# A new table of places for the operations of a fused decoder layer on one core, with five more unread products

## The chip, the cores and the metric

The kernel runs on one core of a Trainium2 chip, in one launch. The metric is the device time of an execution in microseconds (us). The core has five engines that run side by side, each through its own list of instructions in order: TensorE (PE, with the weight loads as PEld), VectorE (DVE), ScalarE (ACT), GpSimd (POOL) and SyncE (SP), which here only issues loads and stores. They wait for one another on semaphores.

## The reference

The input `x` is 64 batches of 64 positions of 128 numbers, `ctx_1024` has the same shape. Cut to what matters:

```python
x = x + attn(layernorm(x))          # a recurrence over the 64 positions
#   inp = x W_in' + b_in; gate = sigmoid(inp W_gate' + b_gate); u = inp B'
#   s_t = gate_t * tanh(s_(t-1) A' + u_t) + (1 - gate_t) * inp_t;  out = s W_out' + b_out
x = x + xattn(layernorm(x), ctx, ctx)   # mLSTM cell, 4 heads of 32
#   input and forget gates from q, k, v; cumulated log forget gates; running maximum;
#   C = (q k' / sqrt(32)) * exp(log_D - max); h = C v / max(|sum C|, exp(-max)); normalised per head
x = x + ffn(layernorm(x))           # top-1 of two experts, 128 to 512 to 128, plus a shared one
```

## The kernel before

**Three kinds of work.** The recurrence of the first sublayer is 64 steps, one after the other, over all 64 batches at once. A step `t` is a product on PE (`step_mm`, L818), a tanh on ACT (`step_th`, L622) and a gated update on DVE (`step_w`, L1093). Its inputs are prepared in eight chunks `c` of 8 positions (operations `prep_*`: statistics L1049, L1056, rstd L484 and L486 on POOL, normalisation L1061, transposes L750, products L781 and L790, `prep_c2` L1081) and added to the bank that the step accumulates in (`base_b` L801, `base_a` L808). The second kind is the attention and the statistics around it, in eight groups `g` of 16 batches and 32 positions each: groups 0 to 3 need the first 32 steps, groups 4 to 7 all 64. The third kind is the feed-forward part of the same groups, 12 tiles per group, each with three products for the first layer (`l1`, L893 to L895), a relu on ACT (L693) and one product for the second layer (`l2`, L904).

**A group** goes through `states` (POOL, L513), `out_product` (PE, L954), `x1` and its statistics (DVE), `ln1_rstd` (POOL), `q0`, `q1` (DVE, L1061), `q_turn`, `q_out`, `gates`, `gates_bias`, `softplus` (ACT), `log_sigmoid`, `rows` (PE, L989, L990), `scans` (DVE, L1219 to L1235: two running scans, L1223 and L1228, on 16 partitions), `a_cols` (PE, L998, L1000), `mask` (POOL, L577), `qk` (PE, L1012), `arg`, `decay_exp`, `c_diag` (DVE, L1249), `pv` (PE, L1024), the head normalisation (`h_*`, with `h_rstd` and `h_out` on POOL), `x2` and its statistics, `x3_0` and `x3_1` (DVE, L1061), `route` (DVE, L1306 to L1312: which expert), `x3_turn`, `x3_out`, `x3_rest` (L1168), `e1_*`, `e0` (POOL, L563), and then the feed-forward tiles. Beside the groups POOL has eight `values` (L494, the context without its means, each after a `value_means` on DVE), eight `residual_base` (L503) and three `w_lo` (L556, the low part of the first-layer weights, each after a `w_hi` on ACT). The context's share of the gates is computed apart (`ctx_copy` L1140, `ctx_gates` L983, `ctx_gates_out` L1198).

**What sets the order.** The table `PLAN` gives every operation a slot. Every engine's program runs through the slots from 0 upward and issues what stands there for it:

```python
            for n in range(SLOTS):
                for t in at("step_mm", n):
                    step(t)
                for m in at("fill", n):
                    mix_free("fill", m)
                    pe.matmul(ps_mix[:, 0:2 * P], ident[:], w_nat[:, 0:2, :].rearrange("p n d -> p (n d)"), start=True, stop=True)
```

So a slot is no time. It only sets the order on each engine; the waits on semaphores do the rest. An operation `fill` (L920) is a product of 256 columns that nobody reads; it goes into the shared PSUM bank `ps_mix`, and so it waits first (`mix_free`, L906 to L915) until the last real content of that bank has been read. Nine kinds of operations use that bank in turn.

Of the kernel before, what the change touches and what calls it, by code (L numbers as in the profile page):

```python
# [1336 lines left out]
```

## Time and profile before

| | us |
|---|---|
| median of 3 runs | 358.97 (357.42 to 358.99) |
| the profiled execution | 356.87 |
| its span | 354.6 |
| PE busy | 311.8 (88%) |
| DVE busy | 249.1 (70%) |
| ACT busy | 153.7 (43%) |
| POOL busy | 147.7 (42%) |

Busy time is the union of the instructions of an engine. An instruction that is held up while it runs counts as busy for its whole length, so a busy engine can be a waiting one. The execution's own time lies 2.27 us over the span of its instructions. The mean granted clock of TensorE was 0.95 of full speed.

### The profile page before, as it was taken

To read this page: it belongs to the slowest core of one execution; us is meant where nothing else is said; L and a number is where in the kernel's file an instruction comes from. 1 tells how busy PE (TensorE), PEld (TensorE's weight loads), DVE (VectorE), ACT (ScalarE), POOL (GpSimd) and SP (SyncE) were. 2 spreads that over 40 slices of the span, in tenths; PEclk is the share of its full clock that TensorE was granted. 3 is DMA by queue.
4 is the path that set the end of the run, shared out by engine and by line. 5 is a ranking of instruction groups with operands and counts; after the bars stand their busy time and mean duration, and the time that the engine had idled before them with its cause. 6 is when DMAs were issued, how large, how long until landed. Compare 5 with 4: busy or idle time off the path is not lost. (4 is left out here: it accounts for less than half of the span.)

```text
span 354.6 us, 6079 instructions
## 1 busy us (share of the span) xinstructions
PE 311.8 (88%) x2060; PEld 224.2 (63%) x2060; DVE 249.1 (70%) x732; ACT 153.7 (43%) x322; POOL 147.7 (42%) x146
## 2 busy tenths in 40 slices
PE   2999897937996698989988999998999899999994
PEld 1777776737785585657755656764765676665661
DVE  3567448886788998688869788669968877846101
ACT  2545341720272137345654554542544344444541
POOL 3544105571155516515453471457365156062200
PEclk9999899965997599999999999999999999999999
DMA  3761501031302000401120020320102003000002
GB/s 91 193 192 50 168 2 31 3 71 18 91 1 61 1 2 0 92 2 32 30 60 8 25 62 0 91 59 3 31 3 59 3 0 92 16 16 1 1 0 59
DMA packets 24240, 15.22 MB, mean 43 GB/s; under 512 B 2809, under 2 KB 21778, under 8 KB 24210
## 3 DMA queue, kind: packets, MB, share of 16 engines
q1 hardware_dynamic: 24210, 14.84, 16.0%
q8 instruction: 16, 0.26, 0.3%
q14 instruction: 14, 0.11, 0.1%
HBM read 12.67 MB, written 2.16 MB: 42 GB/s over the span
## 5 line engine op out<-in xcount | busy, mean ns | idle before, releaser
L904 PE MATMUL ps_l<-hid,w_sb 128*128 128x512 f32 x192 | 94.1, 599 | 0.0
L693 ACT ACTIVATE hid<-ps_l,bias_cols 128x512 f32<-128x512 f32 x96 | 65.1, 685 | 53.4 <-PE ps_l L895 45.2
L893 PE MATMUL ps_l<-x_hi,w_hi 128*128 128x512 f32 x96 | 55.1, 574 | 0.0
L904 PEld LDWEIGHTS ps_l<-hid,w_sb 128*128 128x128 f32 x192 | 34.1, 189 | 19.2 <-issue 12.5
L622 ACT ACTIVATE th<-ps_pre 128x64 f32<-128x64 f32 x64 | 14.3, 223 | 59.5 <-PE ps_pre L818 58.3
L895 PE MATMUL ps_l<-x_hi,w_lo 128*128 128x512 f32 x96 | 37.9, 394 | 0.0
L894 PE MATMUL ps_l<-x_lo,w_hi 128*128 128x512 f32 x96 | 37.7, 393 | 0.0
L1093 DVE SCALAR_TENSOR_TENSOR neg_tg<-neg_tg,th 128x64 f32<-128x64 f32 x64 | 19.9, 311 | 22.3 <-ACT th L622 21.7
L818 PEld LDWEIGHTS ps_pre<-neg_tg,a_neg 128*128 128x128 f32 x126 | 22.9, 206 | 16.3 <-DVE neg_tg L1093 13.5
L818 PE MATMUL ps_pre<-neg_tg,a_neg 128*128 128x64 f32 x126 | 25.5, 287 | 7.0 <-DVE neg_tg L1093 6.2
L484 POOL TENSOR_SCALAR var_g<-mv_g 128x4 f32<-128x4 f32 x16 | 3.4, 211 | 64.6 <-DVE mv_g L1056 64.4
L893 PEld LDWEIGHTS ps_l<-x_hi,w_hi 128*128 128x128 f32 x96 | 18.1, 189 | 11.7 <-issue 7.4
L563 POOL TENSOR_TENSOR x_hi<-x_hi 128x512 fp32r<-128x512 f32 x8 | 10.6, 1320 | 34.6 <-DVE x_lo L1171 34.6
L894 PEld LDWEIGHTS ps_l<-x_lo,w_hi 128*128 128x128 f32 x96 | 18.2, 190 | 10.1 <-issue 8.8
L513 POOL TENSOR_TENSOR s_t<-c,neg_tg 128x512 f32<-128x512 f32 x8 | 15.9, 1985 | 20.0 <-DVE neg_tg L1093 11.6
L920 PE MATMUL ps_mix<-w_nat,ident 128*128 128x256 f32 x60 | 20.0, 438 | 4.7 <-DVE ctx_gates L1198 3.7
L486 POOL TENSOR_TENSOR h_rstd<-h_ve,minus_half 128x16 f32<-128x16 f32 x8 | 23.6, 2950 | 0.7
L1249 DVE SCALAR_TENSOR_TENSOR c_diag<-ps_att,decay 64x1024 f32<-64x1024 f32 x16 | 19.5, 1219 | 3.4 <-PE ps_att L1012 2.3
L895 PEld LDWEIGHTS ps_l<-x_hi,w_lo 128*128 128x128 f32 x96 | 18.0, 188 | 4.2
L1061 DVE TENSOR_SCALAR x<-x,mv_g,rstd_g 128x128 f32<-128x128 f32 x32 | 17.9, 622 | 3.4 <-POOL rstd_g L486 3.2
L577 POOL TENSOR_TENSOR decay<-causal,a_cols 128x1024 f32<-128x1024 f32 x8 | 15.9, 1993 | 8.0 <-ACT a_cols L732 8.0
L1157 DVE TENSOR_TENSOR x<-ps_mix,x 128x512 f32<-128x512 f32 x8 | 5.4, 678 | 17.9 <-PE ps_mix L750 17.8
(176 smaller groups left out, 636.7 us busy)
## 6 DMA issues: line engine op xcount, KB each, us to landing
arg<-row_scratch SPq DMA_DIRECT2D x16, 256.0 KB, 4.0
x_tb<-in_x SPq DMA_DIRECT2D x16, 128.0 KB, 2.9
ctx_nat<-in_ctx SPq DMA_DIRECT2D x8, 256.0 KB, 3.4
x_g<-in_x SPq DMA_DIRECT2D x32, 64.0 KB, 2.6
out_x<-x SPq DMA_DIRECT2D x32, 64.0 KB, 1.8
w_nat<-in_L_ffn_w SPq DMA_DIRECT2D x1, 512.0 KB, 5.4
w_sb<-in_L_ffn_w SPq DMA_DIRECT2D x1, 512.0 KB, 4.3
w_nat<-in_L_ffn_sw SPq DMA_DIRECT2D x1, 256.0 KB, 3.9
```

Of the source, the lines that this page charges most:

```text
L486: pool.tensor_tensor(dst, ve, minus_half[:, 0:width], ALU.pow).then_inc(signal, 1)
L513: pool.tensor_tensor(s_t[:], c2[:, t0 + 1:t0 + SH + 1, b0:b0 + GB].rearrange("p t b -> p b t"), w2n[:, t0:t0 + SH, b0:b0 + GB].rearrange(" ...
L693: act.activation(hid[:, m % 3, :], ps_l1[k % 2][:], ACT.Relu, bias=bias_cols[:, k:k + 1]).then_inc(hid_ready, 1)
L818: pe.matmul(ps_pre[t // CT % 2][:, col:col + NB], a_neg[:], w2n[:, t - 1, :], start=False, stop=True, skip_group_check=True).then_inc(pre_ ...
L893: pe.matmul(ps_l1[k % 2][:], w1_hi[:, e, col:col + P], x3_hi[:, e, :], start=True, stop=False)
L894: pe.matmul(ps_l1[k % 2][:], w1_hi[:, e, col:col + P], x3_lo[:, e, :], start=False, stop=False)
L895: pe.matmul(ps_l1[k % 2][:], w1_lo[:, e, col:col + P], x3_hi[:, e, :], start=False, stop=True).then_inc(l1_done, 1)
L904: pe.matmul(ps_l2[:], w2_sb[:, k, :], hid[:, n % 3, :], start=(k == 0), stop=(k == NK - 1)).then_inc(l2_done, 1)
L920: pe.matmul(ps_mix[:, 0:2 * P], ident[:], w_nat[:, 0:2, :].rearrange("p n d -> p (n d)"), start=True, stop=True)
L1061: last = dve.tensor_scalar(dst[:, k, :], src[:, k, :], mv[:, k, 0:1], rs[:, k:k + 1], ALU.subtract, ALU.mult)
L1093: dve.scalar_tensor_tensor(w2n[:, t, :], neg_tg[:, t, :], 1.0, th[:, t % 2, :], ALU.subtract, ALU.mult).then_inc(w_ready, 1)
L1249: last = dve.scalar_tensor_tensor(c_diag[r, :, j, :], ps_att[r].rearrange("p a (c s) -> p (a c) s", s=SH), DH ** -0.5, decay[r], ALU.mult, ...
```

## The change

Only the table `PLAN` differs. Nearly every operation has another slot, and `fill` has 35 entries where it had 30; all other operations are as many as before. The code below the table is the same. Of the table, the lines that the prediction speaks of most:

```diff
-    "values": (123, 131, 139, 289, 338, 450, 457, 462),
+    "values": (20, 89, 265, 268, 330, 405, 440, 467),
...
-    "w_lo": (300, 294, 333),
+    "w_lo": (351, 345, 370),
...
-    "states": (226, 309, 408, 548, 686, 697, 868, 878),
+    "states": (223, 236, 424, 472, 684, 697, 795, 886),
...
-    "fill": (364, 60, 227, 135, 388, 73, 246, 332, 185, 155, 256, 8, 357, 262, 395, 321, 22, 398, 242, 252, 10,
-        254, 158, 354, 182, 248, 347, 218, 221, 324),
+    "fill": (161, 10, 239, 171, 194, 11, 24, 340, 344, 380, 343, 258, 428, 260, 430, 157, 377, 277, 252, 436, 520,
+        7, 208, 385, 9, 192, 187, 26, 438, 85, 421, 350, 304, 379, 348),
```

**POOL, from the fourth of the `values` (index 3) to the last `w_lo`, before.** The scans of group 0 on DVE stand beside these rows: their slot is 293, that of the first row 289.

```order
L494 TENSOR_TENSOR v_ones<-ctx_nat,v_mean 128x16x32
L556 TENSOR_TENSOR w_lo<-w_nat,w_hi 128x512 x2
L513 TENSOR_TENSOR s_t<-c,neg_tg 128x512
L577 TENSOR_TENSOR decay<-causal,a_cols 128x1024
L503 TENSOR_TENSOR x_g<-x_g,b_out_rows 128x512
L556 TENSOR_TENSOR w_lo<-w_nat,w_hi 128x512
```

The same place now, from the `states` of group 0 to the `mask` of group 0:

```order
L513 TENSOR_TENSOR s_t<-c,neg_tg 128x512
L503 TENSOR_TENSOR x_g<-x_g,b_out_rows 128x512
L513 TENSOR_TENSOR s_t<-c,neg_tg 128x512
L484 TENSOR_SCALAR var_g<-mv_g 128x4
L486 TENSOR_TENSOR rstd_g<-var_g,minus_half 128x4
L484 TENSOR_SCALAR var_tb<-mv_tb 128x4
L486 TENSOR_TENSOR rstd_tb<-var_tb,minus_half 128x4
L494 TENSOR_TENSOR v_ones<-ctx_nat,v_mean 128x16x32 x2
L503 TENSOR_TENSOR x_g<-x_g,b_out_rows 128x512
L577 TENSOR_TENSOR decay<-causal,a_cols 128x1024
```

The `states` of group 1 moved ahead of the first `ln1_rstd`, two `values` and a `residual_base` come ahead of the gates, all three `w_lo` went behind the `mask` (slots 345, 351, 370, beside `c_diag` and `q_heads`), and nothing stands beside the scans (slot 288) any more.

**PE, from the rows of group 0 (L990) to its columns (L998), before** (L781 and L790: products of the preparation, L750 into ps_l_0: transposes of it and of the context):

```order
L990 MATMUL ps_mix<-ident,g_i 16x128
L801 MATMUL ps_pre<-inp,b_t 128x256
L781 MATMUL ps_l_1<-xn_t,w_in_t 128x256 x2
L818 MATMUL ps_pre<-neg_tg,a_neg 128x64
L801 MATMUL ps_pre<-inp,b_t 128x256
L750 MATMUL ps_l_0<-ident,ctx_nat 128x128 x4
L998 MATMUL ps_mix<-ident,a_rows 32x16 x4
```

and now:

```order
L990 MATMUL ps_mix<-ident,g_i 16x128
L790 MATMUL ps_l<-inp,w_gate_t 128x256
L818 MATMUL ps_pre<-neg_tg,a_neg 128x64
L781 MATMUL ps_l_1<-xn_t,w_in_t 128x256 x2
L750 MATMUL ps_l_0<-ident,ctx_nat 128x128 x4
L801 MATMUL ps_pre<-inp,b_t 128x256
L983 MATMUL ps_mix<-gw_kv,ctx_g 128x8 x4
L920 MATMUL ps_mix<-w_nat,ident 128x256
L998 MATMUL ps_mix<-ident,a_rows 32x16 x4
```

A share of the gates (L983) and one unread product (L920) came in between, both of them users of `ps_mix`.

**DVE, from the normalisation of group 4 (L1061) to the residual sum of group 6 (L1146), before:**

```order
L1061 TENSOR_SCALAR x<-x,mv_g,rstd_g 128x128 x4
L1306 ISA x_e,route<-x,route_diff 128x128
...
L1310 TENSOR_SCALAR pick<-route 128x4
L1312 TENSOR_TENSOR x_e<-x,pick 128x512
L1168 TENSOR_TENSOR x_lo<-ps_mix,x_hi 128x512
L1240 TENSOR_TENSOR decay<-decay,arg 128x1024
L1146 TENSOR_TENSOR x<-ps_mix,x_g 128x512
```

and now:

```order
L1061 TENSOR_SCALAR x<-x,mv_g,rstd_g 128x128 x4
L1240 TENSOR_TENSOR decay<-decay,arg 128x1024
L1168 TENSOR_TENSOR x_lo<-ps_mix,x_hi 128x512
L1306 ISA x_e,route<-x,route_diff 128x128
...
L1310 TENSOR_SCALAR pick<-route 128x4
L1312 TENSOR_TENSOR x_e<-x,pick 128x512
L1249 SCALAR_TENSOR_TENSOR c_diag<-ps_att,decay 64x32x32
L1146 TENSOR_TENSOR x<-ps_mix,x_g 128x512
```

The reading of the transposed group (L1168), for which PE waits before it may use `ps_mix` again, stood behind the routing and stands ahead of it now.

## Rows read from the trace of the kernel before

**Rows 1.** Stretches: length, busy time of each engine (x instructions), granted clock, DMA share, GB/s
```profile
14.00:53.00 39.00, 35.42 (x200) 28.93 (x199) 24.39 (x100) 17.55 (x54) 10.51 (x18) 0.96 0.37 103
53.00:126.00 73.00, 56.80 (x398) 48.13 (x397) 60.65 (x161) 22.36 (x55) 34.50 (x30) 0.79 0.13 34
73.00:90.00 17.00, 11.44 (x49) 9.92 (x49) 12.08 (x23) 3.73 (x9) 5.99 (x5) 0.50 0.23 47
111.00:124.00 13.00, 9.87 (x44) 8.24 (x44) 11.75 (x34) 2.49 (x9) 7.35 (x7) 0.50 0.15 41
126.00:182.00 56.00, 52.86 (x410) 38.01 (x410) 43.55 (x132) 29.43 (x60) 24.35 (x21) 1.00 0.14 34
182.00:350.00 168.00, 159.52 (x1023) 103.30 (x1021) 115.10 (x318) 78.51 (x136) 71.25 (x57) 1.00 0.09 25
```
**Rows 2.** Groups of DVE instructions in 53 to 126 us: busy us, mean ns | idle before
```profile
L1093 DVE SCALAR_TENSOR_TENSOR neg_tg<-neg_tg,th 128x64 f32<-128x64 f32 x18 | 6.9, 381 | 5.0 <-ACT th L622 4.7
L1140 DVE COPY ctx_g<-ctx_t 128x512 f32<-128x512 f32 x6 | 4.4, 734 | 0.0
L1061 DVE TENSOR_SCALAR x<-x,mv_g,rstd_g 128x128 f32<-128x128 f32 x4 | 4.3, 1139 | 0.0
L1223 DVE TENSOR_TENSOR_SCAN cs_rows<-seg_keep,lf_rows 16x132 f32<-16x132 f32 x2 | 3.6, 1798 | 0.1
L1228 DVE TENSOR_TENSOR_SCAN m_rows<-seg_drop,a_rows 16x132 f32<-16x132 f32 x2 | 2.6, 1320 | 0.1
L1221 DVE COPY a_rows<-m_carry 16x4 f32<-16x4 f32 x2 | 2.3, 1134 | 0.0
```
**Rows 3.** Durations by line over the whole span: ns min/median/max, first and last start
```profile
L1093 DVE SCALAR_TENSOR_TENSOR neg_tg<-neg_tg,th x64: 190/226/1797, 15.4 to 182.0; 128x64 f32<-128x64 f32 x64
L1140 DVE COPY ctx_g<-ctx_t x8: 398/421/1390, 40.0 to 123.7; 128x512 f32<-128x512 f32 x8
L1061 DVE TENSOR_SCALAR q_nat<-x,mv_g,rstd_g x32: 334/342/347, 61.6 to 285.1; 128x128 f32<-128x128 f32 x32
L1223 DVE TENSOR_TENSOR_SCAN cs_rows<-seg_keep,lf_rows x8: 420/421/2145, 70.5 to 292.2; 16x132 f32<-16x132 f32 x8
L1221 DVE COPY a_rows<-m_carry x8: 149/149/1161, 69.3 to 292.0; 16x4 f32<-16x4 f32 x8
L1249 DVE SCALAR_TENSOR_TENSOR c_diag<-ps_att,decay x16: 1183/1222/1228, 92.1 to 308.4; 64x1024 f32<-64x1024 f32 x16
```
**Rows 4.** Order of time around step 17: start, us, engine, line [idle before <-releaser]
```profile
32.78 3.06 POOL L494 TENSOR_TENSOR v_ones<-ctx_nat,v_mean 128x512 f32<-128x512 f32 x3
33.84 2.60 DVE L1061 TENSOR_SCALAR x_tb<-x_tb,mv_tb,rstd_tb 128x128 f32<-128x128 f32 x4
36.62 0.43 PE L818 MATMUL ps_pre<-neg_tg,a_neg 128*128 128x64 f32 x2 [1.74 <-DVE neg_tg L1093]
39.08 2.02 PE L920 MATMUL ps_mix<-w_nat,ident 128*128 128x256 f32 x4
```
**Rows 5.** The same view, the scans and first columns of groups 0 and 1
```profile
69.15 2.49 POOL L556 TENSOR_TENSOR w_lo<-w_nat,w_hi 128x512 fp32r<-128x512 f32 x2
71.60 2.02 POOL L513 TENSOR_TENSOR s_t<-c,neg_tg 128x512 f32<-128x512 f32 x1
74.76 0.40 PE L998 MATMUL ps_mix<-ident,a_rows 16*32 16x16 f32 x8 [3.71 <-DVE nmc_rows L1235]
...
110.56 1.86 PE L983 MATMUL ps_mix<-gw_kv,ctx_g 128*128 128x8 f32 x8 [2.63 <-DVE nmc_rows L1235]
```
**Rows 6.** The same view: idle PE behind DVE, later in the span
```profile
152.98 0.63 PE L750 MATMUL ps_mix<-ident,x 128*128 128x128 f32 x4 [1.54 <-DVE x L1061]
187.59 0.63 PE L750 MATMUL ps_mix<-ident,x 128*128 128x128 f32 x4 [2.55 <-DVE x L1061]
248.61 1.16 PE L954 MATMUL ps_mix<-w_out_t,s_t 128*128 128x128 f32 x8 [2.10 <-DVE x_lo L1168]
276.88 1.16 PE L954 MATMUL ps_mix<-w_out_t,s_t 128*128 128x128 f32 x8 [1.67 <-DVE x_lo L1168]
```

More of the change, by code:

```diff
@@ L53 @@
-    "ctx_gates_out": (213, 317, 329, 476, 231, 284, 421, 441),
-    "residual_base": (233, 327, 418, 445, 612, 681, 873, 961),
-    "states": (226, 309, 408, 548, 686, 697, 868, 878),
-    "out_product": (235, 334, 458, 572, 693, 784, 874, 965),
[7 rows of a table removed]
-    "q_turn": (265, 366, 492, 604, 723, 813, 905, 994),
-    "q_out": (270, 370, 496, 608, 725, 816, 908, 997),
-    "q_heads0": (275, 387, 507, 624, 748, 851, 944, 1005),
-    "q_heads1": (330, 392, 511, 627, 766, 854, 947, 1038),
-    "gates": (273, 374, 499, 616, 727, 817, 909, 998),
@@ L69 @@
-    "gates_bias": (277, 380, 503, 620, 732, 820, 912, 1002),
-    "softplus": (279, 390, 505, 629, 733, 822, 914, 1006),
-    "log_sigmoid": (288, 399, 514, 637, 736, 825, 917, 1009),
-    "rows": (290, 401, 515, 641, 738, 828, 920, 1010),
-    "scans": (293, 403, 518, 644, 740, 831, 923, 1012),
-    "bounce": (301, 412, 523, 649, 745, 834, 928, 1018),
-    "a_cols": (305, 425, 545, 663, 751, 855, 933, 1024),
-    "a_cols_out": (307, 428, 550, 670, 753, 859, 953, 1027),
-    "mask": (319, 435, 559, 673, 757, 862, 954, 1031),
@@ new lines @@
+    "residual_base": (229, 271, 378, 505, 691, 712, 731, 915),
+    "states": (223, 236, 424, 472, 684, 697, 795, 886),
+    "out_product": (231, 319, 461, 575, 693, 791, 881, 974),
[7 rows of a table added]
+    "q_turn": (266, 358, 496, 608, 725, 817, 909, 1001),
+    "q_out": (267, 362, 500, 611, 728, 820, 912, 1003),
+    "q_heads0": (297, 368, 515, 630, 742, 825, 925, 1015),
+    "q_heads1": (305, 402, 534, 632, 755, 854, 935, 1028),
+    "gates": (270, 367, 503, 620, 730, 823, 914, 1004),
+    "gates_bias": (274, 373, 509, 626, 736, 828, 918, 1007),
@@ new lines @@
+    "softplus": (276, 376, 511, 640, 738, 830, 920, 1009),
+    "log_sigmoid": (283, 384, 521, 650, 741, 833, 924, 1014),
+    "rows": (286, 390, 522, 654, 745, 836, 926, 1017),
+    "scans": (288, 393, 524, 657, 748, 839, 928, 1019),
+    "bounce": (295, 400, 529, 662, 751, 843, 933, 1024),
+    "a_cols": (306, 414, 550, 671, 760, 850, 936, 1027),
+    "a_cols_out": (308, 415, 562, 675, 763, 853, 947, 1035),
+    "mask": (311, 418, 563, 678, 766, 856, 948, 1037),
+    "arg": (325, 433, 574, 692, 781, 870, 957, 1052),
@@ new lines @@
+    "qk": (322, 423, 537, 658, 779, 865, 952, 1057),
+    "decay_exp": (332, 463, 580, 694, 783, 879, 961, 1061),
[3 rows of a table added]
+    "h_n": (374, 498, 609, 726, 818, 910, 1000, 1079),
+    "h_square": (383, 506, 617, 733, 826, 916, 1005, 1082),
+    "h_var": (388, 513, 618, 737, 829, 919, 1008, 1085),
+    "h_rstd": (392, 517, 623, 740, 832, 923, 1012, 1088),
+    "h_y": (406, 531, 641, 753, 845, 939, 1026, 1096),
+    "h_out": (411, 535, 643, 757, 847, 940, 1029, 1098),
[7 rows of a table added]
+    "route": (448, 558, 669, 782, 877, 965, 1060, 1118),
[10 rows of a table added]
@@ L153 @@
+    "ctx_evac": (50, 81, 116, 227, 251, 300, 369, 401),
+    "rest_turn": (38,),
+    "rest_out": (92,),
+    "load_small": (2,),
+    "load_group": (4, 31, 275, 326, 542, 584, 699, 798),
+    "load_rows": (27, 163, 5, 155, 111),
+    "load_w1": (158, 151),
+    "load_w2": (108, 148),
+    "fill": (161, 10, 239, 171, 194, 11, 24, 340, 344, 380, 343, 258, 428, 260, 430, 157, 377, 277, 252, 436, 520,
+        7, 208, 385, 9, 192, 187, 26, 438, 85, 421, 350, 304, 379, 348),
 }
```

103 lines of the change are left out of this document (43 added, 60 removed), and 78 rows, old and new, of the table PLAN.

## The prediction

> **What bounds the kernel now.** I first read the busy times of the engines by stretch, with the granted clock of TensorE beside them [rows 1]. From 182 us to 350 us PE is busy 159.52 of 168.00 us at full clock: this part is bound by PE's own work, and can only lose its 8.5 us of idle time. The same holds for 126 to 182 us (52.86 of 56.00). From 53 to 126 us it is otherwise: PE is busy 56.80 of 73.00 us, and at a mean clock of 0.79. In two stretches inside, 17.00 and 13.00 us long, the clock stands at 0.50 throughout, which is the lower of its two levels, 1.2 GHz. PE was busy 11.44 and 9.87 us in them; at the upper level that work takes half, 10.7 us less. DVE is busy 60.65 of the 73.00 us. So I asked next what DVE does there.
>
> The groups of its instructions in that stretch [rows 2], held against the durations of the same lines over the whole span [rows 3], show that much of it is no work. The scan L1223 takes 421 ns as its median, but 1798 ns as a mean of two here; L1061 has a mean of 1139 ns against 342; L1221, on 16x4 numbers, 1134 against 149. Summed: L1093 18 x (381 - 226) = 2.8 us, L1140 6 x (734 - 421) = 1.9, L1061 4 x (1139 - 342) = 3.2, L1223 2 x (1798 - 421) = 2.75, L1228 (same shape as L1223) 2 x (1320 - 421) = 1.8, L1221 2 x (1134 - 149) = 2.0. That is **14.4 us in which DVE is held**.
>
> Third, the order of time says by whom. At 33.84 us four L1061 take 2.60 us, while three `values` (L494) run on POOL for 3.06 us [rows 4]. In the scans of group 0 POOL runs two `w_lo` (2.49 us from 69.15 us) and then `states` (2.02 us from 71.60 us), and PE sits idle 3.71 us until the scans are through [rows 5]. In the scans of group 1 the idle time is 2.63 us. Each of the two stretches at half clock follows such a wait of PE. But c_diag (L1249), which has one operand in PSUM, is never above 1228 ns in 16 instructions [rows 3], and the normalisation of q, 32 of L1061, never above 347 ns.
>
> Last I looked for idle PE later on: 1.54 us at 152.98 us and 2.55 us at 187.59 us behind L1061, 2.10 us at 248.61 us and 1.67 us at 276.88 us behind the read of the transposed group (L1168) [rows 6]. Together 7.9 us.
>
> **The change part by part.** The code is the same, so the mechanism can only be what stands beside what. The instructions are the same too but for five unread products.
>
> *The first 32 steps.* Three `values` in a row beside steps 15 to 18 are gone. They cost: four L1061 in 2.60 us instead of some 1.4 us (4 x 0.342), then 1.74 us of idle PE until the late step [rows 4]; and the clock fell behind that, so that the two unread products at 39.08 us took 2.02 us, where at full clock they would take half, 1.0 us. The 1.2 us on DVE lie inside the 1.74 us, so I take 1.7 + 1.0 = 2.7 us off. Against that, four unread products stand ahead of step 1 where two stood. At full clock a pair is 1.0 us, and step 1 queues behind it: +1.0, between 0 and 1.0. Two single `values` (3.06 / 3 = 1.0 us each) now stand beside steps 2 and 11; between 0 and 2.0 us, I take 0.3 since one step's slack on DVE covers most. **Sum: -1.4 us.** SP's queue is other, too: chunk 2 is loaded behind a 256 KB piece of the context instead of the 512 KB of the experts' first layer; I cost it at nothing, since the chunk is not later in the queue, and its cover is the same step 1.
>
> *53 to 126 us, DVE held.* Off come the scans' 2.75 + 1.8 + 2.0 = 6.55 us, since nothing but rstd stands beside either scan now; the 3.2 us of L1061 in group 0 (one `values` beside it where a `mask`, a `residual_base` and three `values` stood); and the 1.9 us of L1140. That is 11.65. What POOL does has only moved, so each piece is costed anew, by the nearest rows: `values` 1.0 us, `w_lo` 1.25 us (2.49 / 2), `states` 2.0 us; `residual_base`, of the same shape as `w_lo`, 1.25 us.
> - `states` of group 1, beside `x1` (one operand in PSUM) and its statistics: 0, at most 2.0.
> - two `values` and a `residual_base` ahead of the gates of group 0, 3.3 us in one piece: DVE has L1061 and L1140 there. Half of it or more shows; I take 2.
> - two `w_lo` beside c_diag, which was never held: 0. The third with a `residual_base` beside the copies of q: 2.5 us, I take 2.
> - one `values`, `h_out`, `mask` 1 and `states` 2 in a row at steps 42 to 44: about 6.3 us, ahead of `prep_c2`, `arg` and a step. Before, a similar string stood beside the second scan. More than before: 1 us, at most 6.3.
> - beside `x3` of group 0: one `values`, 1 us.
>
> That is 6 us given back, so **-5.6 us**. If POOL held DVE in the old share, 14.4 of the 34.50 us that it is busy [rows 1], nothing would be gained; if the new places cost nothing, 11.65 would.
>
> The Trainium skill (SBUF — State Buffer, Who interferes with whom) gives the rule: the second pair of SBUF ports of VectorE is lent out as a whole, so a VectorE instruction with two inputs in SBUF waits for a GpSimd instruction that reads SBUF, and copies and `tensor_scalar` can wait as well. By that rule alone the four in a row would cost their whole 6.3 us, since `arg`, `prep_c2` and the steps all read two inputs from SBUF, and the sum would be 5.3 us worse. The trace so far shows less than full holding: 14.4 of 34.50 us.
>
> *The clock.* The waits that came ahead of the two half-clock stretches, 3.71 and 2.63 us, should go with the scans' holding. PE has now, between the rows and the columns of group 0, a share of the gates and an unread product more. If the clock stays at its upper level, PE's 21.3 us there shrink by 10.7 us, but most of it lay in waiting for DVE. Bounds 0 and 10.7; I take a quarter, **-2.7 us**, because DVE and not PE sets the pace of this part.
>
> *After 126 us.* The 7.9 us of idle time have their causes in the order: `mask` beside L1061 in groups 1 and 2, the routing with a `mask`, `states` and `residual_base` beside it ahead of L1168 in groups 4 and 5. Now `mask` comes behind the normalisation and the routing in groups 1 and 2, L1168 ahead of the routing in group 4, and in group 5 `residual_base` is out of the way. What is late next is a new neighbour: `residual_base` 6 and 7 came between `q_turn` and the gates of other groups. I take half, **-3.9 us**; bounds 0 and -7.9.
>
> *Five more unread products.* 0.5 us each at full clock, 2.5 us. All but one stand in the part where PE waits for DVE. **0**; +2.5 if that cover is gone.
>
> **Sum:** -1.4 - 5.6 - 2.7 - 3.9 = -13.6 us, so 356.87 - 13.6 = 343.3 us for the profiled execution. The median of the runs is 2.1 us above it, which gives **345.4 us**.
>
> **The rivals.** *All of it:* no stretch at half clock, no late idle time, the new places half as dear. -1.4 - 8.6 - 8 - 7.9 = -25.9, but PE would then bind in the middle part as well and five products count, +2.5: -23.4, 335.6 us. For it: PE is over 94% busy whenever it is fed [rows 1]. Against: every piece of POOL's work still has to run somewhere. *Partly:* the clock falls once more, in another place, and half of the late gain is lost: -1.4 - 3 - 0 - 2 = -6.4, 352.6 us. For it: the clock fell three times before. *Nothing:* POOL holds DVE 14 us again elsewhere; the end stays at 359 us. *Slower:* the place is group 0's attention, steps 33 to 44. If DVE is held for the full length of POOL's strings there, 3.3 + 2.5 + 6.3 = 12.1 us, against 11.65 taken off (+0.45), and PE idles behind it until the clock falls a third time, for a mean stretch (10.7 / 2 = 5.3 us), and the unread products, which queue for `ps_mix` in front of steps, count in full (+2.5), while the late gain shrinks to 1 and the early one stays, this is 0.45 + 5.3 + 2.5 - 1 - 1.4 = +5.9, 364.9 us. It decides once the new holding passes that taken off and the clock is no better. *The change doesn't do what it says:* the order of each engine was read above, and it did move, so this gets nothing.
>
> **How the numbers follow.** Chances: the forecast, as a band from 340 to 350, 0.44; all of it 0.15; partly 0.20; nothing 0.08; slower 0.13. A measurement here can tell about 0.5%, 1.8 us. Faster by over that is 0.44 + 0.15 + 0.20 = 0.79, within it 0.08, slower 0.13. The range goes from 335, which takes in the case that all of it comes, to 358, which takes in the partial one and some of nothing; left out are the slower case, the rest of nothing and what lies below 335.
>
> **What would show it.** Right: the scans of groups 0 and 1 near 421 ns in their two scans; no idle PE over 2 us at a scan; the granted clock at 1.00 from 53 us to the first L893, which comes some 8 to 10 us earlier than it did; the first idle times after it under 1 us. Step by step: the step at index 18 no later than 35 us; c_diag unchanged beside `w_lo`. Wrong: L1093, L1081 or L1240 taking 2 us and more around steps 42 to 44, with a half-clock stretch behind them; or a middle part as short as forecast whose gain is gone by the end, since something other than PE then binds the last 170 us.

## The result, and the profile after

The changed kernel takes **341.27 us** (median; 340.31 to 341.88 us) where the kernel before, run beside it, takes 358.35 us: a ratio of 0.9516, with a 95% interval of 0.9473 to 0.956. The forecast was 345.4 us, with a range from 335 to 358, so the kernel is 4.1 us faster than forecast. Now and then a single execution comes out 1.5% or more longer at a lower granted clock (one of four here, 347.78 us); such executions are left out of the ratios.

The profiled execution of the changed kernel took 341.88 us, with a span of 340.1 us where the kernel before had 354.6. The page, in its first part (busy time, share, instructions):

```profile
span 340.1 us, 6099 instructions
PE 311.0 (91%) x2070; PEld 225.3 (66%) x2070; DVE 229.5 (67%) x732; ACT 154.2 (45%) x322; POOL 150.6 (44%) x146
```

PE's work is what it was (311.8 us before) and so is POOL's (147.7), but DVE is busy for 19.6 us less with the same 732 instructions. So the time came out of holding and of waits, as the forecast had it. By stretches, of the changed kernel (length, busy time of each engine, granted clock, DMA share, GB/s):

```profile
14.00:51.00 37.00, 35.26 (x204) 28.19 (x202) 23.62 (x101) 15.93 (x51) 9.58 (x17) 1.00 0.36 107
51.12:120.09 68.97, 57.63 (x405) 49.13 (x405) 52.66 (x158) 25.04 (x58) 35.50 (x30) 0.83 0.14 39
105.00:111.60 6.60, 3.92 (x26) 3.28 (x28) 6.48 (x13) 1.01 (x5) 4.61 (x4) 0.50 0.18 45
120.10:335.70 215.60, 210.94 (x1435) 142.11 (x1433) 148.03 (x450) 107.42 (x195) 98.36 (x80) 1.00 0.12 29
```

and the two stretches of the kernel before that answer to the second and the last, cut at the same events (the L1093 of the step at index 31, and the first L893):

```profile
52.86:125.73 72.87, 56.67 (x397) 47.98 (x395) 60.52 (x160) 22.48 (x54) 34.50 (x30) 0.79 0.13 34
125.70:350.30 224.60, 212.95 (x1435) 141.64 (x1433) 158.96 (x450) 107.96 (x195) 95.60 (x78) 1.00 0.11 28
```

| part | before | after | change | forecast |
|---|---|---|---|---|
| up to the step at index 31 | 52.86 | 51.12 | -1.7 | -1.4 |
| from there to the first L893 | 72.87 | 68.97 | -3.9 | -8.3 (DVE held -5.6, clock -2.7) |
| from the first L893 to the end of the span | 228.9 | 220.0 | -8.9 | -3.9 |
| sum | 354.6 | 340.1 | -14.5 | -13.6 |

The sum came out within 1 us, but two of its parts are wrong by 4 to 5 us, with opposite signs. What follows is about these two. The other 3.2 us of the 4.1 lie outside the sum: the forecast put the median 2.1 us above the profiled execution, as it was before (358.97 and 356.87), and it came 0.6 us below it (341.27 and 341.88), which is 2.7 us; and the execution is now 1.8 us longer than its span, not 2.3.

The groups of DVE's instructions from 51 to 120 us answer to [rows 2] (busy us, mean ns | idle before):

```profile
L1093 DVE SCALAR_TENSOR_TENSOR neg_tg<-neg_tg,th 128x64 f32<-128x64 f32 x18 | 7.8, 432 | 3.9 <-ACT th L622 3.8
L1061 DVE TENSOR_SCALAR x_tb<-x_tb,mv_tb,rstd_tb 128x128 f32<-128x128 f32 x10 | 5.1, 562 | 0.0
L1081 DVE SCALAR_TENSOR_TENSOR c<-neg_tg,inp 128x512 f32<-128x512 f32 x3 | 4.4, 1464 | 0.0
L1140 DVE COPY ctx_g<-ctx_t 128x512 f32<-128x512 f32 x6 | 3.5, 580 | 0.0
L1061 DVE TENSOR_SCALAR x<-x,mv_g,rstd_g 128x128 f32<-128x128 f32 x4 | 1.1, 334 | 0.0
L1221 DVE COPY a_rows<-m_carry 16x4 f32<-16x4 f32 x2 | 1.0, 509 | 0.0
L1223 DVE TENSOR_TENSOR_SCAN cs_rows<-seg_keep,lf_rows 16x132 f32<-16x132 f32 x2 | 0.8, 422 | 0.1
```

Both scans of both groups (L1228 takes 420 ns) stand at their undisturbed duration, as forecast, and so does the L1061 of group 0. The six groups of [rows 2] were held for 14.4 us; by the same reckoning they are now held for 18 x (432 - 226) = 3.7, 6 x (580 - 421) = 0.95 and 2 x (509 - 149) = 0.7, together 5.4 us. L1081 and the L1061 of x_tb, which those rows left out, are held about 1 us more than before. DVE's busy time says the same without any reckoning: 60.52 us fell to 52.66, by **7.9 us**.

Why only 3.9 of them reached the end of the stretch is in the first two numbers of the rows by stretch. DVE was *not* busy for 72.87 - 60.52 = 12.35 us before and for 68.97 - 52.66 = 16.31 us after. Half of what the holding gave back became idle time of DVE. The order of time of the changed kernel shows two places. At the rows of group 1, where DVE did not wait at all before (start, us, engine):

```profile
92.28 2.93 PE L920 MATMUL ps_mix<-w_nat,ident 128*128 128x256 f32 x6 [1.51 <-DVE g_f L1192]
94.29 0.17 DVE L1206 SCALAR_TENSOR_TENSOR log_f<-g_f,ln_f 128x16 f32<-128x16 f32 x1 [0.17 <-ACT ln_f L725]
96.71 1.06 PE L920 MATMUL ps_mix<-w_nat,ident 128*128 128x256 f32 x2
98.36 0.27 PE L990 MATMUL ps_mix<-ident,g_i 128*16 128x128 f32 x1
98.67 0.16 DVE L1219 COPY lf_rows<-cs_carry 16x4 f32<-16x4 f32 x1 [3.18 <-PE ps_mix L990]
```

`log_f` is ready at 94.46 us, but four unread products at half clock and three products of the preparation stand on PE ahead of the rows, and DVE waits 3.18 us. And at steps 42 to 44:

```profile
103.57 1.48 POOL L584 TENSOR_TENSOR h_y<-h_y,ow_rows 128x512 f32<-128x512 f32 x1 [3.77 <-DVE h_y L1278]
105.08 0.69 DVE L1284 TENSOR_TENSOR x<-x,h_y 128x512 f32<-128x512 f32 x1 [1.15 <-POOL h_y L584]
105.20 2.33 POOL L577 TENSOR_TENSOR decay<-causal,a_cols 128x1024 f32<-128x1024 f32 x1 [0.16 <-ACT a_cols L732]
105.69 1.93 DVE L1093 SCALAR_TENSOR_TENSOR neg_tg<-neg_tg,th 128x64 f32<-128x64 f32 x1
107.50 1.91 POOL L513 TENSOR_TENSOR s_t<-c,neg_tg 128x512 f32<-128x512 f32 x1
107.54 2.42 DVE L1081 SCALAR_TENSOR_TENSOR c<-neg_tg,inp 128x512 f32<-128x512 f32 x1
107.67 0.69 PE L818 MATMUL ps_pre<-neg_tg,a_neg 128*128 128x64 f32 x2 [2.98 <-DVE neg_tg L1093]
```

Here L1093 takes 1.93 us under `mask` and L1081 takes 2.42 us under `states`; each ends 0.1 to 0.6 us after POOL's instruction beside it (107.53 and 109.41 us). This is the holding that the forecast had named as a sign of being wrong. A stretch at half clock runs across it (105.00 to 111.60 us above; two of the same length start at 74.2 and 91.2 us, and one of 3.4 us at 53.7), but it had begun at 104.9 us, before L1093 was held, so the holding did not set it off.

PE's idle times over 0.5 us from 150 us to the last group's end answer to [rows 6] (between the first L893 and 150 us there are two more, 0.69 and 0.96 us, where the kernel before has one of 1.25):

```profile
157.57 0.63 PE L750 MATMUL ps_mix<-ident,q_nat 128*128 128x128 f32 x4 [0.51 <-DVE q_nat L1061]
233.06 0.63 PE L750 MATMUL ps_mix<-ident,x 128*128 128x128 f32 x4 [0.52 <-DVE x L1061]
273.13 0.63 PE L750 MATMUL ps_mix<-ident,q_nat 128*128 128x128 f32 x4 [0.56 <-DVE q_nat L1061]
```

Of the 7.9 us of [rows 6] 2.0 are left (these three and one of 0.43 us), where I had taken half. All of PE's idle time after the first L893 fell from 224.60 - 212.95 = 11.65 to 215.60 - 210.94 = 4.66 us, and its busy time by 2.0 us with the same number of instructions. Of these 2.0 us 1.4 are in L893 (55.1 us before, 53.7 after); no run shows why.

DVE's groups after the first L893 show where POOL's work went. Before, 125.7 to 350.3 us, and then the changed kernel, 120.1 to 335.7 us:

```profile
L1306 DVE CUSTOM_DVE_ANT_0 x_e<-x,route_diff 128x128 f32<-128x128 f32 x28 | 13.7, 544 | 0.1
L1061 DVE TENSOR_SCALAR x<-x,mv_g,rstd_g 128x128 f32<-128x128 f32 x28 | 13.6, 548 | 3.4 <-POOL rstd_g L486 3.2
L1182 DVE COPY q_heads<-q_t 32x512 f32<-32x512 f32 x24 | 11.8, 490 | 0.3
```

```profile
L1182 DVE COPY q_heads<-q_t 32x512 f32<-32x512 f32 x24 | 15.0, 623 | 0.3
L1061 DVE TENSOR_SCALAR x<-x,mv_g,rstd_g 128x128 f32<-128x128 f32 x28 | 7.8, 341 | 8.9 <-POOL rstd_g L486 8.9
L1306 DVE CUSTOM_DVE_ANT_0 x_e<-x,route_diff 128x128 f32<-128x128 f32 x28 | 6.5, 288 | 0.1
```

The routing (L1306) and the normalisation ahead of it gave back 7.2 and 5.8 us; the copies of q, which few things wait for, took on 3.2 us, and the normalisation of q 2.1 (its mean went from 343 to 421 ns in 24 instructions).

### The profile page after: what moved, and what is told of

The parts are those of the page before. It is cut to its first block and busy times, and to the rows that moved or that the text cites. A ratio compares the mean times of both kernels' runs of the same rounds, so it can differ in the third digit from the quotient of the medians.

```text
span 340.1 us, 6099 instructions
## 1 busy us (share of the span) xinstructions
PE 311.0 (91%) x2070; PEld 225.3 (66%) x2070; DVE 229.5 (67%) x732; ACT 154.2 (45%) x322; POOL 150.6 (44%) x146
## 5 line engine op out<-in xcount | busy, mean ns | idle before, releaser
L893 PE MATMUL ps_l<-x_hi,w_hi 128*128 128x512 f32 x96 | 53.7, 559 | 0.1
L818 PEld LDWEIGHTS ps_pre<-neg_tg,a_neg 128*128 128x128 f32 x126 | 21.5, 193 | 16.1 <-DVE neg_tg L1093 12.4
L1093 DVE SCALAR_TENSOR_TENSOR neg_tg<-neg_tg,th 128x64 f32<-128x64 f32 x64 | 19.3, 301 | 17.6 <-ACT th L622 17.2
L818 PE MATMUL ps_pre<-neg_tg,a_neg 128*128 128x64 f32 x126 | 23.9, 272 | 6.4 <-DVE neg_tg L1093 5.4
L893 PEld LDWEIGHTS ps_l<-x_hi,w_hi 128*128 128x128 f32 x96 | 18.1, 189 | 11.5 <-issue 6.4
L577 POOL TENSOR_TENSOR decay<-causal,a_cols 128x1024 f32<-128x1024 f32 x8 | 16.0, 1998 | 19.6 <-ACT a_cols L732 19.6
L920 PE MATMUL ps_mix<-w_nat,ident 128*128 128x256 f32 x70 | 22.0, 433 | 2.1 <-DVE g_f L1192 1.9
L1249 DVE SCALAR_TENSOR_TENSOR c_diag<-ps_att,decay 64x1024 f32<-64x1024 f32 x16 | 19.5, 1217 | 1.2 <-ACT decay L737 0.8
L1012 PE MATMUL ps_att<-q_heads,ctx_t 128*64 128x128 f32 x256 | 18.4, 305 | 1.0 <-DVE q_heads L1182 1.0
L1012 PEld LDWEIGHTS ps_att<-q_heads,ctx_t 128*64 128x64 f32 x256 | 16.5, 156 | 4.2 <-issue 3.1
L1182 DVE COPY q_heads<-q_t 32x512 f32<-32x512 f32 x32 | 18.3, 572 | 0.4
```

The source lines that it names most:

```text
L818: pe.matmul(ps_pre[t // CT % 2][:, col:col + NB], a_neg[:], w2n[:, t - 1, :], start=False, stop=True, skip_group_check=True).then_inc(pre_ ...
L893: pe.matmul(ps_l1[k % 2][:], w1_hi[:, e, col:col + P], x3_hi[:, e, :], start=True, stop=False)
L1012: last = pe.matmul(ps_att[S * j:S * j + S, r // 2, m * P:(m + 1) * P], ctx_t[:, b0 + b, :], q_heads[:, b].rearrange("p h s -> p (h s)"), s ...
L1093: dve.scalar_tensor_tensor(w2n[:, t, :], neg_tg[:, t, :], 1.0, th[:, t % 2, :], ALU.subtract, ALU.mult).then_inc(w_ready, 1)
L1182: last = dve.tensor_copy(q_heads[r, :, h, :], q_t[r])
L1249: last = dve.scalar_tensor_tensor(c_diag[r, :, j, :], ps_att[r].rearrange("p a (c s) -> p (a c) s", s=SH), DH ** -0.5, decay[r], ALU.mult, ...
```

## The experiments

Twelve kernels ran, each beside the kernel before on its chip (medians 356.77, 357.77 and 357.75 us in the three sets). Each changes slots only or leaves out unread products, so what it computes is unchanged. Three times are read from the trace of one execution of each kernel: the L1093 of the step at index 31 (S), the first L893 (L), the end of PE's work (E). The **middle** is L - S (72.9 us before, 69.0 after), the **late part** is E - L (224.6 and 215.6).

### Two halves of the change

e5 orders every engine as before up to the first L893 and as in the change from there on; e6 the other way round. The unread products went with their places, so e5 has 31 and e6 has 34. The rows of the table were merged and their slots counted anew; two of them against the kernel before stand here (the first three slots of each are those of the first part):

```diff
 e5
-    "residual_base": (233, 327, 418, 445, 612, 681, 873, 961),
+    "residual_base": (233, 327, 418, 501, 687, 708, 727, 911),
-    "states": (226, 309, 408, 548, 686, 697, 868, 878),
+    "states": (226, 309, 408, 468, 680, 693, 791, 882),
 e6
-    "residual_base": (233, 327, 418, 445, 612, 681, 873, 961),
+    "residual_base": (229, 271, 378, 468, 616, 685, 877, 965),
-    "states": (226, 309, 408, 548, 686, 697, 868, 878),
+    "states": (223, 236, 424, 552, 690, 701, 872, 882),
```

> Half of the change: every engine keeps the order of the kernel before up to the first product of the experts (L893, at 125.8 us before), and has the changed kernel's order from there on. Theory (the late gain is its own, and is the idle time of PE that went: after the first L893 the changed kernel has 4.7 us of idle PE where the kernel before has 11.6, and 1.9 us less of busy time): nothing moves before the first L893, and the rest is 8 to 9 us shorter, so 0.974 to 0.980 of the kernel before. Rival (the late part is only short because the middle part left work done or buffers free for it): 0 to 4 us, 0.989 to 1.0. Rival (my forecast of half, 3.9 us): 0.989.

> The other half of the change: the changed kernel's order up to the first L893, the order of the kernel before from there on. Theory (the parts add up): the first L893 comes 5.7 us earlier, as in the changed kernel, and the rest is as before, 228.9 us, so 5 to 6 us off in all, 0.983 to 0.987 of the kernel before. Rival (PE's own work binds the late part and it absorbs a gain of the middle part): less than 3 us off, over 0.991. Rival (the late part needs the new order to follow a new middle part at all, since its buffers come free at other times): no gain or slower.

Measured: e5 347.27 us, 0.9716 (0.9672 to 0.976); e6 351.48 us, 0.9823 (0.9787 to 0.9859). The product of the two ratios is 0.954; the whole change has 0.9516. The stretch after the first L893, of e5 and of e6:

```profile
124.90:340.90 216.00, 211.18 (x1434) 142.21 (x1432) 147.85 (x449) 108.14 (x195) 97.53 (x79) 1.00 0.12 29
```

```profile
119.70:344.20 224.50, 212.74 (x1433) 141.18 (x1431) 158.81 (x450) 107.28 (x195) 97.74 (x80) 1.00 0.11 28
```

The late part takes 216.0 us with the new order and 224.5 with the old, whichever first part stands ahead of it. So the parts add up, the late gain is the late order's own (e5's ratio lies a little below the 0.974 to 0.980 of its theory), and neither the rival of work left done nor that of an absorbed gain holds. L comes at 119.70 us in e6, as in the changed kernel.

### What makes the late gain

```diff
 e2
-    "states": (226, 309, 408, 548, 686, 697, 868, 878),
+    "states": (226, 309, 408, 473, 686, 697, 868, 878),
-    "a_cols": (305, 425, 545, 663, 751, 855, 933, 1024),
-    "a_cols_out": (307, 428, 550, 670, 753, 859, 953, 1027),
-    "mask": (319, 435, 559, 673, 757, 862, 954, 1031),
+    "a_cols": (305, 425, 557, 677, 751, 855, 933, 1024),
+    "a_cols_out": (307, 428, 560, 679, 753, 859, 953, 1027),
+    "mask": (319, 435, 561, 680, 757, 862, 954, 1031),
-    "route": (443, 570, 678, 774, 863, 955, 1049, 1112),
+    "route": (443, 570, 678, 774, 871, 964, 1049, 1112),
...
 e9, besides
-    "residual_base": (233, 327, 418, 445, 612, 681, 873, 961),
+    "residual_base": (233, 327, 418, 445, 690, 711, 731, 915),
 states 6: 868 to 790
```

> The kernel before, with only the four late places of the prediction changed: mask and the evacuation of the columns of groups 2 and 3 behind the normalisation or the routing (a_cols, a_cols_out and mask), states 3 from slot 548 to 473, and the routing of groups 4 and 5 (863 to 871, 955 to 964) behind the transposed group's read. Theory (the idle times of PE late in the span have their causes in these places): no change before the first L893 at 125.8 us, and the four idle times of 1.54 to 2.55 us shrink, the sum by 4 to 8 us, to 350 to 354. Rival (something else is late next, so that half is given back): 1 to 3.5 us, 355 to 357. Rival (the late gain of the change lies in the experts' products, whose order is new too): within 1 us of 358.4.

> The kernel before with the nine late pieces of the run e2 and, besides, POOL's states and residual_base of the second half placed as in the change: residual_base 4 to 7 from slots 612, 681, 873, 961 to 690, 711, 731, 915, and states 6 from 868 to 790. In e2 DVE was busy for 8.7 us less after the first L893, yet only 0.9 us came off, because PE then stood 2.76 us behind states (which had residual_base ahead of it) and 2.12 us behind L1146 (which had L1306 ahead, held by residual_base and states). Theory (the late gain is the placing of POOL's strings, and needs all of it): those two idle times go, and 5 to 8 us come off the kernel before, 0.978 to 0.986 of it. Rival (PE's own new order of products and turns is needed too): 1 to 3 us, 0.992 to 0.997.

Measured: e2 355.94 us, 0.9973 (0.9944 to 1.0003), which can't be told from no change; e9 352.16 us, 0.9865 (0.9809 to 0.992). The late part is 223.6 us in e2 and 221.0 in e9. In e2 two of the four idle times shrank (1.54 to 0.70 us, 1.67 to 1.04), and the other two came back in another place (order of time, e2):

```profile
190.81 1.13 PE L954 MATMUL ps_mix<-w_out_t,s_t 128*128 128x128 f32 x8 [2.76 <-POOL s_t L513]
250.95 0.66 PE L750 MATMUL ps_mix<-ident,y_t 128*128 128x128 f32 x4 [2.12 <-DVE x L1146]
```

The first waits for `states`, which has `mask` (now late) and `residual_base` ahead of it in POOL's queue; the second waits behind two L1306 that take 1.37 and 2.10 us beside a `residual_base` and a `states`. With these placed as in the change (e9) the second is gone, and the first is a wait for L1168 instead:

```profile
187.95 1.16 PE L954 MATMUL ps_mix<-w_out_t,s_t 128*128 128x128 f32 x8 [2.12 <-DVE x_lo L1168]
273.62 0.66 PE L750 MATMUL ps_mix<-ident,y_t 128*128 128x128 f32 x4 [0.93 <-DVE x L1146]
```

L1306 takes 287 ns as its mean in e9, as in the changed kernel, and still only 3.6 of the 9.0 us of the late part are there. Some 40% of the late gain is the placing of fourteen late slots, eight of them POOL's. POOL's late order in e9 is that of the change but for three small exchanges, so the rest goes with the new orders of PE, DVE and ACT; no run here splits that further. The time of e9 lies between the two expectations; part of it is not late at all, since S came at 51.31 us in this execution (see the clock, below).

### What makes the middle gain

```diff
 e1
-    "values": (123, 131, 139, 289, 338, 450, 457, 462),
+    "values": (123, 131, 139, 268, 338, 450, 457, 462),
-    "w_lo": (300, 294, 333),
+    "w_lo": (355, 351, 370),
-    "states": (226, 309, 408, 548, 686, 697, 868, 878),
+    "states": (226, 236, 408, 548, 686, 697, 868, 878),
 e10, besides
+    "values": (123, 131, 139, 268, 338, 404, 437, 462),
-    "residual_base": (233, 327, 418, 445, 612, 681, 873, 961),
+    "residual_base": (233, 271, 379, 510, 612, 681, 873, 961),
 e8, in the changed kernel
-    "w_lo": (351, 345, 370),
+    "w_lo": (289, 288, 370),
 w_hi 0: 338 to 250; states 1: 236 to 290
```

> The kernel before, with only five pieces of POOL's work moved: the three w_lo from beside the scans of group 0 to beside c_diag (slots 300, 294, 333 to 355, 351, 370), states 1 from 309 to 236 and values 3 from 289 to 268. Theory (DVE was held at the scans by exactly these, and PE waited behind it): the two scans of group 0 come near 421 ns, the idle time of PE before its columns (3.71 us) falls under 2 us, the first half-clock stretch shrinks or goes, and the time falls by 4 to 8 us, to 350 to 354. Rival (POOL's work holds DVE wherever it stands): the scans are short, but L1093, L1140, L1061 or L1240 further on take as much more, and the time stays within 1.5 us of 358.4. Rival (the clock falls all the same): 1 to 4 us, 354 to 357.

> The kernel before with the five pieces of e1 and five more of POOL's middle part placed as in the change: residual_base 1 to 3 from slots 327, 418, 445 to 271, 379, 510, values 5 from 450 to 404 and values 6 from 457 to 437. In e1 the first L893 came only 0.8 us earlier, because mask, residual_base and values, unmoved, then held a step and L1061 for 1.5 and 1.7 us. Theory (the middle gain is POOL's placing, all of it together): L1061 and L1093 are held less, DVE's held time falls from 18 us to about 11, and the first L893 comes 3 to 5 us earlier than before, 121 to 123 us, for a time of 0.984 to 0.992 of the kernel before. Rival (the orders of DVE and PE around the rows and columns are needed too): the first L893 at 124 us or later, 0.995 to 1.0.

> The changed kernel with only the holding at the scans of group 0 put back: w_hi 0, two w_lo and states 1 in front of and beside them (w_hi 0 from slot 338 to 250, w_lo 345 and 351 to 288 and 289, states 1 from 236 to 290). Theory (the removed holding at the scans was worth most of the middle part's gain): L1223, L1228 and L1221 take over 1000 ns in group 0 again, PE is idle for 3 us and more before the columns, the clock falls there, and the time rises by 3 to 6 us, to 344 to 347. Rival (DVE has slack elsewhere that takes it up, since w_lo and states are then missing at other places): under 1.5 us, 341 to 343.

e1: three of its four executions took 358.27 to 359.25 us and the fourth 352.93 us, so its time settles nothing; its trace (of the longest one) shows what became of the waits. The scans of group 0 are at 420 ns and the 3.71 us of idle PE ahead of the columns are gone, yet the middle is 71.8 us, 1.1 less. What comes behind is held as before:

```profile
75.93 1.91 POOL L577 TENSOR_TENSOR decay<-causal,a_cols 128x1024 f32<-128x1024 f32 x1 [6.95 <-ACT a_cols L732]
...
76.21 1.71 DVE L1093 SCALAR_TENSOR_TENSOR neg_tg<-neg_tg,th 128x64 f32<-128x64 f32 x1 [1.59 <-ACT th L622]
77.84 2.30 DVE L1061 TENSOR_SCALAR x_tb<-x_tb,mv_tb,rstd_tb 128x128 f32<-128x128 f32 x2
```

e10 moves those too: 355.74 us, 0.9954 (0.9919 to 0.999), and in the trace L at 121.81 us:

```profile
52.71:121.81 69.10, 55.23 (x397) 46.06 (x396) 56.89 (x160) 22.55 (x54) 33.69 (x29) 0.85 0.14 35
```

Its middle is 69.1 us, the changed kernel's 69.0, although DVE is busy for 4.2 us more there. So in the profiled execution ten pieces of POOL's work, moved alone, give the whole middle gain of 3.9 us. But this was one of its shortest executions, with 20.5 us of half clock in the middle where the changed kernel has 23.9; over all of them (353.16 to 358.36 us) less than half of it is left, 0.5%. L fell where the theory had it, the ratio at the edge of where the rival had it. That POOL's placing gives some of the middle gain is shown; that it gives all of it is not.

e8 took 346.49 us, 0.9703 (0.965 to 0.9755), 5.2 us over the 341.27 of the changed kernel, the size that the theory had, but by another victim. Its profiled execution took 344.91 us, and its middle 72.5 us, 3.5 more than the changed kernel's. The scans of group 0 were not held at all (421 and 420 ns), one of group 1 for 0.8 us; `w_lo` and `states` came earlier than I had meant and met the L1061 of x_tb:

```profile
64.21 2.48 POOL L556 TENSOR_TENSOR w_lo<-w_nat,w_hi 128x512 fp32r<-128x512 f32 x2
66.65 1.89 POOL L513 TENSOR_TENSOR s_t<-c,neg_tg 128x512 f32<-128x512 f32 x1
63.66 4.97 DVE L1061 TENSOR_SCALAR x_tb<-x_tb,mv_tb,rstd_tb 128x128 f32<-128x128 f32 x4
68.69 1.11 PE L750 MATMUL ps_l<-ident,x_tb 128*128 128x128 f32 x4 [3.40 <-DVE x_tb L1061]
```

Four L1061 take 4 x 0.342 = 1.4 us undisturbed and 4.97 here: DVE is held for 3.6 of POOL's 4.37 us. PE waits 3.40 us behind them, where it waited 3.71 behind the scans: it is not the scan itself that is dear, another such operation on which PE waits costs about as much.

### Are the unread products in the way?

```diff
 e3: the changed kernel without the four of slots 377, 379, 380, 385
 e4: the changed kernel without any
-    "fill": (161, 10, 239, 171, 194, 11, 24, 340, 344, 380, 343, 258, 428, 260, 430, 157, 377, 277, 252, 436, 520,
-        7, 208, 385, 9, 192, 187, 26, 438, 85, 421, 350, 304, 379, 348),
+    "fill": (
+    ),
```

> The changed kernel without the four unread products of slots 377, 379, 380 and 385, which stand on PE ahead of the rows of group 1 and took 2.93 and 1.06 us there at half clock. Theory (they are in the way: DVE was idle for 3.18 us before L1219, which waits for these rows): the rows come 2 to 4 us earlier and the time falls to 337.5 to 340 from 341.3. Rival (they hold the clock): the stretch at half clock behind them starts earlier or gets longer, and the time rises by 2 to 5 us, to 343 to 346. Rival (something else, as the steps on DVE, sets the pace there): within 1 us of 341.3.

> The changed kernel without any of its 35 unread products. Theory (they hold the clock where PE would else be idle): more stretches at half clock than the three of 6.8 us, in the first 50 us too, and the time rises by 4 to 15 us, to 345 to 356. Rival (they only cost): those ahead of step 1 and ahead of the rows of group 1 go, the clock is as before or better, and the time falls by 2 to 5 us, to 336 to 339.

e3: 342.34 us, 0.9569 (0.9523 to 0.9615), which can't be told from the changed kernel; e4: 343.24 us, 0.9597 (0.955 to 0.9644), between its two expectations, with an interval that only just touches the changed kernel's (0.9473 to 0.956). So all 35 together are worth some 2 to 3 us, and cost nothing that can be seen. In e3 the rows did come earlier: L1219 started at 95.08 us where it had been 98.67; 0.7 us of these 3.6 were there at S already. But the earlier group met POOL at another moment:

```profile
101.74 1.90 POOL L577 TENSOR_TENSOR decay<-causal,a_cols 128x1024 f32<-128x1024 f32 x1
101.81 2.38 DVE L1284 TENSOR_TENSOR x<-x,h_y 128x512 f32<-128x512 f32 x1 [1.15 <-POOL h_y L584]
104.11 1.92 DVE L1093 SCALAR_TENSOR_TENSOR neg_tg<-neg_tg,th 128x64 f32<-128x64 f32 x1
106.09 0.69 PE L818 MATMUL ps_pre<-neg_tg,a_neg 128*128 128x64 f32 x2 [5.10 <-DVE neg_tg L1093]
```

and PE's idle time there grew from 2.98 to 5.10 us. In e4 the half-clock stretches before L add up to 54.6 us instead of 23.9, so the products do hold the clock. That trace is of its longest execution (347.28 us), where L comes 5.4 us later than in the changed kernel: 30.7 us more of half clock went with 5.4 us more of time. The other four (341.76 to 343.35 us) had a mean granted clock of 0.930 to 0.935 where the changed kernel has 0.960. So a us of half clock cost much less than half a us there, and I read that as PE's slack where it waits for DVE.

### A kernel that leaves the string out of the way

e7 is e3 with `states` 2 at slot 352 instead of 424. e11 is the changed kernel with one slot changed, e12 has this slot, e3's four products left out, and `states` 2 at 379:

```diff
     "step_w": (..., 386, 404,
-        419, 431, ...
+        415, 431, ...
```

> The changed kernel without the four unread products of slots 377 to 385, as in the run before, and with states 2 at slot 352 instead of 424, beside the reading of h (one operand in PSUM) and not behind mask 1. In the run without the four products the rows came 3.6 us earlier, but then mask and states held L1284 for 2.38 us, L1093 for 1.92, and PE was idle for 5.10 us. Theory (the gain is eaten by that string): without states in it L1093 is not held and the time falls by 1.5 to 2.5 us below 341.3, to 339 to 340. Rival (states 2 holds DVE in its new place as well, or mask alone suffices): 341 to 343. A version that may beat both kernels.

> The changed kernel with one slot different: DVE does the step at index 43 (step_w 43, slot 419 to 415) ahead of the sum x + h_y (L1284) and not behind it. Its th is ready some 2 us before L1284 gets its operand from POOL, and PE is then idle for 2.98 us before the next product of the steps. Theory (the step waits in DVE's queue, behind an operation that itself waits for POOL and may be held by mask): the idle time falls under 1.5 us and the first L893 comes 1 to 2 us earlier, so 339.5 to 340.5 us. Rival (L1284 and the path through the routing to L893 set the time, not the steps): the idle time moves, the first L893 stays within 0.5 us, and the time within 0.7 us of 341.3.

> The same step ahead of L1284, and the four unread products at slots 377 to 385 left out, and states 2 at slot 379, behind residual_base 2, beside the reading of h (L1269, one operand in PSUM) and its variance. In e7, states 2 at slot 352 came late and held the normalisation of q (L1061, 2.78 us for four). Theory: the 3.6 us by which the rows come earlier without the four products are kept at last: the first L893 at 115.5 to 117 us (120.1 in the changed kernel), and the time 336.5 to 339. Rival (as in e3 and e7, something else holds the path to L893): 339.5 to 342. A version that may beat both kernels.

e7: 340.81 us, 0.9534 (0.9482 to 0.9587), no change that the times can tell: `states` 2 now stood beside the L1061 of q, four of which took 2.78 us instead of 1.4, and `mask` still held L1284, so PE was idle for 3.5 us. In its trace the middle is 66.0 us all the same, 3.0 less than the changed kernel's, but S came 0.9 us later, so L is 2.0 us earlier. e11: 339.55 us, 0.9519 (0.9466 to 0.9573): the idle time of 2.98 us fell to 0.49, but L stayed at 120.6 us, 68.5 us behind S. The ratio is the changed kernel's, and by the trace the rival holds. The trace is of its longest execution (342.41 us), though; the other three took 338.86 to 339.79 us, so a gain of the size that the theory had is not ruled out. e12: **338.30 us, 0.9454 (0.9406 to 0.9502)**, with L at 114.89 us. Its middle is 63.9 us, 5.1 less than the changed kernel's. What was a knot at steps 42 to 44 now reads:

```profile
100.98 0.69 DVE L1284 TENSOR_TENSOR x<-x,h_y 128x512 f32<-128x512 f32 x1
101.59 0.68 DVE L1081 SCALAR_TENSOR_TENSOR c<-neg_tg,inp 128x512 f32<-128x512 f32 x1
102.39 1.91 POOL L577 TENSOR_TENSOR decay<-causal,a_cols 128x1024 f32<-128x1024 f32 x1 [1.45 <-ACT a_cols L732]
```

The step, the sum (L1284) and L1081 all pass ahead of `mask`, and the last two are not held. (The step is, for 1.0 us: its L1093 takes 1.20 us beside `h_out`, L584.) The half clock in the middle adds up to 23.9 us as in the changed kernel, so the gain is not the clock's. Two of the three edits were run without the others: leaving the four products out took 0.8 us off the middle (e3), the step's slot 0.5 (e11). `states` 2 at 379 was not run alone. Three of the four executions took 336.67 to 338.38 us and the fourth 343.50; three of the changed kernel's took 340.31 to 341.88 and the fourth 347.78. But the two did not run in one set and the intervals of their ratios overlap: a gain of some 2 to 3 us is likely and not settled.

## Why the prediction was right, and where it was not

**The first 32 steps** (-1.4 forecast, -1.7 measured): the size is right, its terms are not. The wait at step 17 went, but the steps ahead of it come later by as much: step 1 by 1.0 us (17.4 where it was 16.4), as forecast, and step 16 by 1.7 where I had 1.3. So the step at index 18 comes at 37.35 us in both kernels, where I had named 35 as a sign. The whole 1.7 us arose behind it, where the kernel before had its clock at half for 3.4 us. In e9, whose first part is that of the kernel before, the clock did not fall there, the two unread products of [rows 4] took 1.08 us instead of 2.02, and S came at 51.31 us, within 0.2 us of the changed kernel's. What I booked as the clock's 1.0 us is 1.5 us. That fall shows in five of the six profiled executions with the old first part (the kernel before, e1, e2, e5, e10) and in none of the seven with the new one and its unread products (the changed kernel, e3, e6, e7, e8, e11, e12). That the forecast of this part came out was in part luck.

**DVE held in the middle** (-5.6): the mechanism was right and the size too small: DVE is busy for 7.9 us less. The scans' 6.55 us, the L1061's 3.2 us and half of the L1140's 1.9 us went. Of the 6 us given back, 2 x 1.7 us came at steps 42 to 44, where I had 1, because the holding there is whole. The Trainium skill (SBUF — State Buffer, Who interferes with whom) has it that the loser is blocked fully; by that rule I had priced the string at 6.3 us and put the rule aside. For the pairs shown above (L1093 under `mask`, L1081 under `states`, in e8 three L1061 under two `w_lo` and a `states`) the trace agrees with the rule. What kept the total low is that few pairs meet, and that c_diag, with `w_lo` beside it, took 1217 and 1228 ns as ever.

**The step that failed** in the middle is the one I never wrote down: that time taken from DVE is time taken from the path. I took DVE's pace to be the middle's, and 4.0 us of it came back as DVE's idle time. That is a net sum of many waits; the largest is the 3.18 us at the rows of group 1, where there was none. It is no cause by itself either: in e3 it is gone, and the middle is only 0.8 us shorter. With it goes the **clock** term: I had it at -2.7 us, a quarter of PE's half-clock work there; three stretches of 6.8 us and one of 3.4 stand where 17.1 and 13.7 stood, 23.9 us instead of 30.8, not none. No run prices the clock alone. At the rate of e4's trace (5.4 us for 30.7 us of half clock, the products' own time left aside) the 6.9 us that went would be worth 1.2 us, an estimate. (In the kernel before the first of the two stretches begins at 73.1 us, inside the wait of 3.71 us and not behind it, as the prediction has it.) Two signs that I had named for the middle failed with these terms: L came 5.7 us earlier and not 8 to 10, and the clock was not at 1.00. The others held: scans at 421 ns, idle PE of 1.65 us at most at a scan, 0.69 and 0.96 us as the first idle times behind L.

**After the first L893** (-3.9): this is the term that was sized wrong. I took half of 7.9 us for fear of what is late next, without a row that gave the half; 5.8 of them went, 1.2 us of smaller idle times went with them, and 2.0 us of busy time that I had not looked for. The two halves of e5 and e6 show it to be the late order's own. The fear was right for an edit of a few pieces (e2: two of four idle times came back elsewhere) and wrong for an order laid out as a whole.

**Five more unread products** at nothing: e3 and e4 bear it out, for another reason in part. The four at the rows kept them back by 2.9 us (3.6 less the 0.7 that e3 had gained before them), and still cost nothing, since the string at steps 42 to 44 took the gain.

Of the rivals, *partly* had the clock right (it fell again, in other places) and the late part wrong; *slower* had one of its places right (the string at steps 42 to 44, 3.4 us of the 6.3 that it gave it). The forecast's band of 340 to 350 took the measured time; that two wrong parts cancelled in the sum is luck.

## What to carry to other kernels

Where two engines can hold each other, look for which operation is held and who waits for it, not for how long the engine is held: here three pieces of POOL's work, the same in both kernels, cost some 3 to 5 us more (3.0 between the profiled executions, 5.2 between the medians) where they hold operations that PE waits for (e8) than beside `c_diag` and `x1`. Cost a re-ordering against the queue that will be waited for next: in the profiled executions one to nine moves (e1, e2, e3, e11) took 0.5 to 1.1 us off their part, and other sets (e9, e10, e12) 3.6 to 5.1. Before taking a busy-time saving as time, compare the *idle* time of the same engine in the same stretch.
